# A graph-attention kernel that sorts its four row tiles in pairs instead of one by one, and gathers from a wider table

## The edit

All four tiles' neighbour sorting is done for two tiles at a time, on tiles twice as wide. The first pair (tiles 0 and 1) is sorted at the end of the pass, the second (2 and 3) in phases 0 and 1; its small matmuls stand among the sums of phase 1. The adjacency tiles 2 and 3 are loaded behind the pass. In the pass VectorE rectifies one row block in four and ScalarE three; `h` is written to the table without its division by the deviation, and the reciprocal deviation is stored beside the scores (two more columns), and multiplied into the scores, the mean and the attention weights (`weights`). The own rows' scores come from a second, narrow table `stab`. The gathered layer-0 lanes have two buffers instead of one; the keys and values have other slots. Every gather waits until the one three before it has landed. The value mean runs in 16 steps of half the size, from phase 1 on.

```diff
-HROW = D + 2 * H
+TROW = 2 * H + 2
+HROW = D + TROW
 CH = 4
 NCHUNK = NT // CH
 XA = 4
 KR = 14
-XA_SLOT, WT_SLOT = 6, 4
-IN_XL = 32
+WT_SLOT = 4
+VB = 2
+NV = -(-NT // VB)
...
+VALUES_AT = {(1, 2): 0, (1, 6): 1, (2, "project"): 2, (2, 0): 3, (2, 2): 4, (2, 4): 5, (2, 6): 6, (2, 8): 7,
+             (3, "project"): 8, (3, 0): 9, (3, 1): 10, (3, 2): 11, (3, 3): 12, (3, 4): 13, (3, 5): 14, (3, 6): 15}
...
+        lanes = [xl[:], slots[:, 0:GS * HROW].rearrange("p (g d) -> p g d", g=GS)]
+        va = slots[:, GS * HROW:front].rearrange("p (k b d) -> p k b d", k=2, b=VB)
+        own = sb("own", [P, RT, TROW])
+        w_sb = sb("w_sb", [P, ND, D])
+        early = sb("early", [P, N + NS * (SEG + TOP) // 2])
+        adjb = early[:, 0:N].bitcast(I32)
+        mask = early[:, N:N + NS * (SEG + TOP) // 2].bitcast(BF16).rearrange("p (s n) -> p s n", s=NS)
+        adj_b = [adjb, slots[:, 0:N].bitcast(I32), adjb, slots[:, front + 3 * 2 * D:front + 3 * 2 * D + N].bitcast(I32)]
...
+                def sum_h(q):
+                    pe.wait_ge(x_rstd, q + 1)
+                    for j in range(CH):
+                        t = q * CH + j
                         for c in range(ND):
+                            last = pe.matmul(acc[c * 32:(c + 1) * 32, 0:P], sco[:, t, 2 * H + 1:TROW].to_broadcast((P, 32)),
+                                             xa[:, q % XA, j, c * P:(c + 1) * P], start=t == 0, stop=t == NT - 1,
                                              tile_position=(0, c * 32), skip_group_check=True)
...
+                pe.wait_ge(sets, 6)
+                for j in range(CH):
+                    transpose_h(0, j)
                 project_a()
+                sum_h(0)
+                for q in range(1, NCHUNK):
+                    transpose_h(q, 0)
+                    node_strips(q - 1)
+                    if q == 6:
+                        degrees(0)
+                    transpose_h(q, 1)
+                    transpose_h(q, 2)
+                    node_scores(q - 1)
+                    if q == 6:
+                        sort_rows(0)
+                    transpose_h(q, 3)
+                    sum_h(q)
+                    if q == 6:
+                        offsets(0)
+                    if q == 7:
                         edges(0)
                 node_strips(NCHUNK - 1)
                 node_scores(NCHUNK - 1)
+                lanes_by_row(0)
                 lanes_by_row(1)
+                spread_mean()
+                for j in range(NTRIO):
+                    strip_masks(0, j)
+                scores0(0)
+                back(0, 0)
+                for g in range(GS):
+                    sum0(0, g)
+                scores0(1)
+                project(0)
+                back(0, 1)
+                project_mean()
+                transpose_o0(0)
                 for j in range(NTRIO):
                     strip_masks(1, j)
+                for p in range(1, RT):
+                    s1, s2 = p - 1, p - 2
+                    has2, more = s2 >= 0, p + 1 < RT
                     for g in range(GS):
                         sum0(p, g)
+                        if g == 3 and p == 1:
+                            degrees(1)
+                        if g == 5 and p == 1:
+                            sort_rows(1)
+                        if g == 7 and p == 1:
+                            offsets(1)
+                        if g == 8 and p == 1:
+                            edges(1)
+                        if g == 4 and p == 2:
+                            scores0(3)
                         if g == 5 and has2:
                             back(1, s2)
                     if has2:
                         sum1(s2, 0)
                     project(p)
+                    if p == 1:
+                        transpose_queries(0)
+                        lanes_by_row(2)
+                        lanes_by_row(3)
+                    if p == 2:
+                        back(0, 3)
+                    sum_v((p, "project"))
                     if has2:
                         sum1(s2, 1)
                         transpose_sums(s2, 0)
                     transpose_o0(p)
                     if has2:
                         transpose_sums(s2, 1)
                         sum1(s2, 2)
                     if p == 2:
                         count_flags()
                     for g in range(GS):
+                        transpose_k(s1, g)
+                        if g:
+                            product(s1, g - 1)
                         if g == 1 and has2:
                             transpose_sums(s2, 2)
+                        if g == 4 and p == 1:
+                            scores0(2)
                         if g == 4 and has2:
                             transpose_outputs(s2)
+                        if g >= 6 and more:
+                            strip_masks(p + 1, g - 6)
+                        sum_v((p, g))
...
+                    if t == 2:
+                        sp.wait_ge(mask_done, 1)
+                    if t == 3:
+                        sp.wait_ge(x_used, NCHUNK)
+                        for q in range(NCHUNK):
+                            sp.wait_ge(h_out[q], 16)
                     sp.dma_start(adj_b[t], adj_t[:, t, :]).then_inc(adj_in[t], 16)
...
+                def store_own(first, end_chunk):
+                    sp.wait_ge(scores_kept, end_chunk)
+                    sp.dma_start(stab_t[:, first * CH:end_chunk * CH, :], sco[:, first * CH:end_chunk * CH, :]
+                                 ).then_inc(score_out, 16)
...
+                load_x(1)
                 load_adj(0)
+                load_x(2)
                 sp.dma_start(cb[:], bconsts).then_inc(bconsts_in, 16)
                 sp.dma_start(base_sb[:], base).then_inc(bconsts_in, 16)
                 load_x(3)
                 for q in range(NCHUNK):
+                    store_h(q)
                     if q >= 2:
                         store_scores(q - 2)
                     if 1 <= q and q - 1 + XA < NCHUNK:
                         load_x(q - 1 + XA)
+                    if q == 2:
                         load_adj(1)
                 store_scores(NCHUNK - 2)
+                store_own(0, NCHUNK - 1)
                 store_scores(NCHUNK - 1)
+                store_own(NCHUNK - 1, NCHUNK)
+                load_adj(2)
+                sp.wait_ge(prep0, 2)
+                load_adj(3)
                 sp.dma_start(w_sb[:], w.rearrange("(c p) n -> p c n", p=P)).then_inc(w_in, 16)
...
+                def pace():
+                    if len(landed) >= AHEAD:
+                        pool.wait_ge(*landed[-AHEAD])
...
+                def gather_lanes(s, g):
+                    if s >= 2:
+                        pool.wait_ge(agg_done, (s - 2) * GS + g + 1)
+                    pace()
+                    pool.indirect_dma_start(lanes[s % 2][:, g, :], None, htab, bass.IndirectOffsetOnAxis(idx[:, s, g:g + 1], 0)
+                                            ).then_inc(lanes_in[s % 2][g], 16)
+                    landed.append((lanes_in[s % 2][g], 16 * (s // 2 + 1)))
...
+                pool.wait_ge(rows_ready, 2)
                 gather_rows(0)
+                gather_rows(1)
                 pool.wait_ge(idx_done, 1)
                 for q in range(NCHUNK):
                     pool.wait_ge(h_out[q], 16)
+                pool.wait_ge(score_out, 16 * (NCHUNK + 2))
                 gather_own(0)
                 for g in range(GS):
+                    gather_lanes(0, g)
+                pool.wait_ge(mask_done, 2)
+                pool.wait_ge(done["wa"], 1)
+                gather_own(1)
+                for g in range(GS):
+                    gather_lanes(1, g)
+                pool.wait_ge(x_used, NCHUNK)
+                for n in (6, 7, 8):
+                    gather_kv(n)
+                pool.wait_ge(mask_done, RT)
+                pool.wait_ge(scanned, RT)
+                for n in range(6):
+                    gather_kv(n)
                 pool.wait_ge(idx_done, 2)
+                gather_own(2)
+                for g in range(GS):
+                    gather_lanes(2, g)
+                gather_rows(2)
+                gather_rows(3)
+                gather_own(3)
+                for n in range(GS, KR):
+                    gather_kv(n)
+                for g in range(GS):
+                    gather_lanes(3, g)
+                for n in range(KR, RT * GS):
+                    gather_kv(n)
                 for s in range(RT):
                     store(s)
...
+                def node_mean(q):
+                    node_statistics(q)
+                    node_offset(q)
+                    t = q * CH + CH - 1
+                    dve.wait_ge(x_mean, q + 1)
+                    dve.tensor_scalar(xa[:, q % XA, CH - 1, :], xa[:, q % XA, CH - 1, :], sco[:, t, 2 * H:2 * H + 1], 0.0,
+                                      ALU.add, ALU.max).then_inc(x_hv, 1)
+                node_mean(0)
+                spread_attention()
```

(151 more changed lines are left out.)

657 lines of the change are left out of this document (281 added, 376 removed).

## The computation

```python
h = relu(layernorm(x))                                  # 4096 x 512
hp = einsum('nd,hdf->hnf', h, W)
e = leaky_relu(f_src[:, :, None] + f_dst[:, None, :])   # f_src, f_dst: hp against two columns of a
out0 = elu(softmax(where(adj > 0, e, -9e15)) @ hp)
x = x + out0
h = relu(layernorm(x))                                  # queries of the second layer
s = einsum('hnd,hmd->hnm', h / 8, x2)                   # x2, v: given keys and values
x = x + softmax(where(adj > 0, s, -9e15)) @ v
```

## The kernel as it stood

| what | value |
|---|---|
| measured time, median of 3 runs | 387.76 us (383.94 to 388.93) |
| the profiled execution's own span, slowest core | 379.1 us (cores 351.1 to 379.1) |
| TensorE busy | 223.2 us, 59% |
| VectorE busy | 152.8 us, 40% |
| ScalarE busy | 140.0 us, 37% |
| GpSimd busy | 82.0 us, 22% |
| data moved | 69.28 MB, mean 183 GB/s |
| share of the chain that ended last | TensorE 44%, VectorE 24%, issue 13%, ScalarE 9% |

### Its profile

One profiled execution on the slowest core, in us unless ns is written; L12 is line 12 of the kernel. 1 busy time (PEld: TensorE's weight loads), 2 busy tenths in 40 slices (PEclk: granted clock), 3 DMA queues, 4 the chain that ended last, 5 costly groups with the idle time before them and its releaser, 6 DMA issues.

```text
span 379.1 us, 7104 instructions; the slowest of 8 cores (351.1 to 379.1 us)
## 1 busy us (share of the span) xinstructions
PE 223.2 (59%) x2345; PEld 175.7 (46%) x2345; DVE 152.8 (40%) x484; ACT 140.0 (37%) x266; POOL 82.0 (22%) x93
## 2 busy tenths in 40 slices
PE   0361773688801387700358749879679957886610
PEld 0361552466500276400247736767458845665410
DVE  0328535433076510038657257511455241265510
ACT  1071963288720223051054135521534344432110
POOL 2000010000055035542214300254220222302110
PEclk9999988769955568975555888978889998999665
DMA  7985599497348396879827811457984197911000
GB/s 176 305 296 222 137 302 244 143 282 274 118 96 220 86 329 170 246 210 288 277 70 201 273 35 30 138 165 176 313 276 140 7 327 236 322 58 57 30 28 5
DMA packets 25096, 69.28 MB, mean 183 GB/s; under 512 B 6368, under 2 KB 6368, under 8 KB 23520
## 3 DMA queue, kind: packets, MB, share of 16 engines
q1 hardware_dynamic: 16032, 36.99, 31.5%
q0 software_dynamic: 9024, 31.79, 28.2%
HBM read 59.07 MB, written 9.70 MB: 181 GB/s over the span
## 4 chain that ended last, share of the span: by engine, by line
PE 44%; DVE 24%; issue 13%; ACT 9%; DMA 3%; DVEq 1%; another core or an unknown queue 1%; ACTq 0%; SPq 0%; POOLq 0%
PE psum L480 11%; PE psum L338 8%; PE psum L493 5%; DVE nth L842 4%; PE psum L377 4%; DVE stx L932 4%; DMA acol_sb<-in_acol 3%; PE psum L522 3%; ACT aggT L1224 2%; PE psum L532 2%; PE psum L542 2%; PE psum L370 2%; PE psum L362 1%; ACT mask L1260 1%; PE psum L552 1%
## 5 line engine op out<-in xcount | busy, mean ns | idle before, releaser
L338 PE MATMUL psum<-cst,kvr 128*128 128x128 f32 x256 | 46.3, 317 | 20.4 <-ACT aggT L1224 14.5
L1224 ACT ACTIVATE aggT<-psum 128x512 f32<-128x512 f32 (+2 forms) x68 | 38.7, 574 | 37.7 <-PE psum L480 31.1
L480 PE MATMUL psum<-a,xl 128*128 128x112 f32 (+1 forms) x288 | 44.9, 325 | 7.2 <-ACT aggT L1224 3.7
L338 PEld LDWEIGHTS psum<-cst,kvr 128*128 128x128 f32 x256 | 33.3, 163 | 31.8 <-issue 31.3
L480 PEld LDWEIGHTS psum<-a,xl 128*128 128x128 f32 x288 | 42.9, 235 | 8.9 <-issue 8.6
L788 POOL DMA_INDIRECT kvr<-in_kv,idx x32 | 30.0, 939 | 67.7 <-DMA kvr<-in_kv,idx 36.9
L776 POOL DMA_INDIRECT xl<-htab,idx x36 | 34.0, 945 | 48.8 <-PE psum L480 41.3
L1224 ACT ACTIVATE kT<-psum 128x512 f32<-128x512 f32 x36 | 21.1, 596 | 24.1 <-PE psum L338 22.0
L1240 ACT ACTIVATE kvr<-kvr,nbx,rstdx 128x512 f32<-128x512 f32 x32 | 25.8, 814 | 2.2 <-DVE nbx L942 2.2
L522 PE MATMUL psum<-kT,q_blk 128*32 128x128 f32 x288 | 16.7, 306 | 9.7 <-ACT kT L1224 8.0
L493 PE MATMUL psum<-aggT,w_sb 128*64 128x128 f32 x256 | 18.0, 299 | 6.1 <-ACT aggT L1224 3.9
(11 more groups left out here) (169 smaller groups left out, 375.9 us busy)
## 6 DMA issues: line engine op xcount, KB each, us to landing
kvr<-in_x SPq DMA_DIRECT2D x8, 1024.0 KB, 10.1
htab<-kvr SPq DMA_DIRECT2D x8, 1024.0 KB, 7.2
adjb<-in_kv SPq DMA_DIRECT2D x8, 1024.0 KB
adjb<-in_adj SPq DMA_DIRECT2D x3, 2048.0 KB, 16.0
kvr<-in_adj SPq DMA_DIRECT2D x1, 2048.0 KB, 14.4
kvr<-in_wt SPq DMA_DIRECT2D x1, 1024.0 KB, 11.8
w_sb<-in_w SPq DMA_DIRECT2D x1, 1024.0 KB, 7.8
cst<-in_consts SPq DMA_DIRECT2D x1, 592.0 KB, 4.7
```

The costliest lines, as they stand in the source:

```text
L338: last = pe.transpose(bank[:, c * P:(c + 1) * P], of(c), ident)
L480: last = pe.matmul(agg[n % 2][:, c * P:c * P + w_], xl[:, g, c * P:(c + 1) * P], a0[:, g, :, 0:NB[g]], start=True, stop=True)
L1224: return act.activation(to, of, ACT.Copy)
```

## A guess before measuring

It took the two sorts outside the pass to hold everything up. Its sum was 387.8 - 28 (phase 0) - 4 (pass) + 8 (phase 1) - 4 (phases 2, 3, tail) + 0 (before phase 0), about 359 us, range 345 to 374.

## On the chip

The changed kernel takes 396.3 us (395.31 to 398.79, 4 runs) against 388.35 us (383.94 to 389.88, 4 runs) for the kernel before on the same chip, 1.020 times as long by these medians. The kernel became slower; whether by more than 2% isn't settled. The forecast was 359 us.

What follows compares the result with a forecast made beforehand.

Steps and rivals of the forecast that it cites:

- Phase 0 loses the sort, 28 us less: Phase 0: the sort no longer stands between tile 0's residual and tile 1's sums, lanes have two buffers; frees about 28 us.
- The gathers take the sort's place in front of phase 0, with no net cost: In front of phase 0: tile 0's gathers, 5 to 8 us slower, replace tile 1's sort as last wait; term 0.
- The pass ends 4 us earlier: The pass: ends about 4 us earlier because ScalarE no longer waits for the deviation, though the pair's sort adds VectorE work.
- The second pair's sort costs 8 us of waits in phase 1: Phase 1: the sort among its sums makes TensorE wait in order on VectorE at four points, 8 us of new waits.
- Phases 2, 3 and the tail gain 4 us: Phases 2, 3 and the tail: some waits on gathers go, 4 us less.
- the slow case: Phases 0 to 3: starved by late gathers, four rounds taking twice 12 us, +48 us, 407 us; slower by over 2%: 0.03.

## Afterwards

### Why the prediction was wrong

The forecast was 359 us and faster; the kernel took 396.3 us against 388.35 us for the one before, 1.020 times as long by the medians (1.031 in the comparison with an interval, 1.019 to 1.043). The main cause: phases 2 and 3 now wait for data that the change asks for too late or too close together. Tile 3's layer-0 lanes stand in GpSimd's single order behind two residual rows and five gathers of keys and values, and seven of the 16 value loads, each started only when one of two small buffers is free, are due one behind another in phase 3's key loop. With only these two orders undone, and every step of the work kept, the kernel took 376.25 us against 383.96 us for the one before, 0.980 in place of 1.020; with the lanes' order alone 386.43 against 384.22 us (1.006). This is not the whole miss: that variant is still far above 359 us, and what is left lies in front of phase 0 and in phase 1.

On the slowest cores, forecast against measured: phase 0 -28 and -24.2 us; the pass and the gathers in front of phase 0 together -4 and +12.7 us; phase 1 +8 and +12.3 us; phases 2, 3 and the tail -4 and +17.4 us. The last is the largest error, 21 us of 46, and the second the next, 17 us. (The forecast's own terms add up to 359.8, not 359.)

Point by point:

- *Phase 0 loses the sort, 28 us less.* Right in mechanism and near in size: the stage fell from 57.2 to 33.2 us (median of the cores). Of what remains, TensorE waited 12.5 us on the slowest core for tile 1's lanes, the neighbours' rows that GpSimd gathers; with the adjacency and weight loads moved out of the way that wait was gone on every core, but the first sum came 4.7 us later and the kernel no faster (399.38 us, 1.039).
- *The gathers take the sort's place in front of phase 0, with no net cost.* The mechanism was right; the term, put at 0, measured +12.7 us. The estimate of 5 to 8 us for slower gathers held: first to last issue took 18.6 us where it took 11.9 (116.54 to 135.14 against 107.41 to 119.3 us). But they also start 9.1 us later, and the first sum comes 12.7 us later on the slowest core. With layer 0's gathers waiting on the one ten before instead of three before, the first sum came 7 us earlier, but the kernel as a whole was no faster (396.8 us, 1.033).
- *The pass ends 4 us earlier.* Wrong where it counts, at the pass's last scores, for which the gathers wait. The last store of `h` was issued at 97.1 us on the slowest core of both kernels, and 1.8 us earlier by the median of the cores. In the changed kernel the chain that ended last runs through the pass's loads and stores (69 of the first 105 us), where in the kernel before it ran mostly through the engines: a store of `h` took 19.6 us to land where it took 7.2, a load of `x` 13.6 where it took 10.1 (medians). Why they take longer was not tried. The last scores came 3.9 us later (108.5 against 104.6 us, medians of the cores). The pair's sort sits in TensorE's and VectorE's order in the last two chunks: TensorE waited 3.6 us for `hot`, a tile of the sort that VectorE writes, and 3.7 and 3.2 us for VectorE to free a bank of the scores.
- *The second pair's sort costs 8 us of waits in phase 1.* Near: TensorE waited 4.5, 2.0 and 0.6 us for three of the sort's tiles (`hot`, `onehot`, `owner`), 7.1 us in all. What the step left out is the sequel: the indices of tiles 2 and 3 are ready only at 209 us, so tile 2's lanes are asked for from 211 us on and `scores0`, the step that computes a tile's layer-0 scores and needs all nine groups of its lanes, waits 7.1 us for them. Phase 1 grew by 14.4 us by the median of the cores.
- *Phases 2, 3 and the tail gain 4 us.* This is the step that failed by most. Instead, phase 2 lost 16.3 us and phase 3 with the tail 10.8 us by the medians of the cores (10.1 and 7.3 us on the slowest). Waits on gathers were to shrink, but a free second buffer starts no gather: the place in GpSimd's order does, and the last lanes of tile 3 were issued at 255.19 us, for a phase whose first sums began at 242.6 us. TensorE stood 11.9 us at `scores0`; with tile 3's lanes asked for first, at most 0.3 us on any core. The value steps do not appear in the forecast, so their waits stood at nothing without a reason. A 512 KB piece takes 7.6 us to land (median) into one of two buffers, and the steps of phase 3's key loop stand 1.4 to 4.7 us apart where the loads are left out (read on one core): TensorE waited 10.3 to 14.5 us a core for them, and with the same steps spread evenly 1.2 us at most.

The outline of the slow case, late gathers, was named, with a chance of 3%, which was far too small. Its arithmetic (each tile's round of ten gathers taking twice its 12 us) held for tile 1 alone, with 26.3 us; tile 0's round took 18.6 us, tile 2's 16.1 us and the nine lanes of tile 3 14.7 us, and for these last two it was the start that came late.

What the Trainium skill says fits the value loads: by "DMA: Bandwidth & Descriptors", section "Queues, rings and completion order", each DMA engine alternates between the queues that have work, packet by packet, so a load from SyncE's queue shares the engines with gathers from GpSimd's. The chain's 8.85 and 10.46 us for single value loads, in stretches where the gathers of keys and values also run, agree with it; no run here takes the gathers away.

What stays open: the 15.2 us that phase 1 still costs in the variant with both orders undone. The waits named above (7.1 us on the sort, 7.1 us on tile 2's lanes) come to about its size, but an earlier second sort wasn't tried. Cores 4 to 7 of that variant hardly wait for tile 2's lanes (0.6 us at most), and phase 1 takes 58.8 to 68.4 us there all the same, so the two waits are not the whole account.

### What to carry to other kernels

When a long stage is taken off the path, list what every later stage needs and when its request stands in the issuing engine's order; a second buffer doesn't advance a request that is queued behind others. Loads through a double buffer need consumers spaced by about half their landing time (here, as an estimate, 7.6 / 2 = 3.8 us); steps closer than that cost some 10 us in phase 3 here, at the same bytes. A summary in which the engines' busy times are unchanged while the chain's DMA share goes from 3% to 45% says to look for waits on data, but not where: 17 of the 45 points lay in the pass, whose last store was issued no later.

### What the runs showed of the hardware that was not expected

TensorE can stand while many gathers are in flight and the profile shows nothing that it waits for. With layer 0's gathers ten deep, such "issue" waits from 185 to 250 us summed to 6.1 to 31.1 us on cores 4 to 7, and to 0.3 us on cores 0 to 3; in the changed kernel, three deep, to 8.7 us at most, and 2.8 to 8.0 us on cores 4 to 7 of two variants that were three deep and ran on the chip of the ten deep one. They turn up on one half of the cores at a time. What causes them stays open. Instructions that arrive late, by the two instruction queues that the profile lists, are one reading, but the trace speaks against it: on core 7, ten deep, no packet of these queues moved from 192 to 236 us (five did on core 0), and yet a wait of 13.3 us ended at 218.5 us. By the Trainium skill, "Runtime: NRT & Kernel Launch", section "Instruction fetch mechanics", each sequencer fetches its next instructions through a DMA queue of its own, and the cost is mostly hidden; no run here isolates that cost.
